# Graph attention edge stage: gamma, beta, x and the square leave GpSimd's arithmetic

## What was changed

GpSimd no longer does arithmetic in the edge stage. ScalarE squares. VectorE multiplies by gamma and writes the product to `y`, which no longer holds x. The output rows are first filled with beta by a DMA, then x is added to them by a DMA from DRAM to DRAM, and then `y` by four DMAs from SBUF, all additions issued by GpSimd. The first gamma of a batch waits until the additions of the batch before have ended. ScalarE's window is put in another order: the deviation of head n-2 is taken at the second comparison of head n's window, where before that of n-1 stood at the window's end; the PSUM copies are moved; and comparisons wait for the masks of each half, no longer for all of `other`. VectorE's scaling moves to the end of the window's first turn.

```diff
...
-                def add_to_y(n):
-
-                    h = n % HEADS
-                    pool.wait_ge(scale_done, done(n))
-                    nc.gpsimd.tensor_tensor(scaled[:], scaled[:], row_of_head(gamma_b, h), ALU.mult
-                                            ).then_inc(gamma_done, 1)
-                    if h == 0:
-                        pool.wait_ge(x_loaded, 16 * done(n // HEADS))
-                    cols = y[:, :, h * HEAD_DIM:(h + 1) * HEAD_DIM]
-                    pool.wait_ge(gamma_done, done(n))
-                    nc.gpsimd.tensor_tensor(cols, cols, scaled[:], ALU.add).then_inc(y_added, 1)
-                    pool.wait_ge(y_added, done(n))
-                    nc.gpsimd.tensor_tensor(cols, cols, row_of_head(beta_b, h), ALU.add
-                                            ).then_inc(y_done, 1)
+                def add_x(b):
+
+                    rows = slice(b * span, (b + 1) * span)
+                    pool.wait_ge(filled, 16 * done(b))
+                    nc.gpsimd.dma_start(out_rows[rows, :], x_rows[rows, :], accum_op=ALU.add,
+                                        max_dma_last_dim=8192).then_inc(x_added, 16)
+
+                def add_y(b):
+
+                    pool.wait_ge(y_done, done(HEADS * b + HEADS - 1))
+                    pool.wait_ge(x_added, 16 * (b + 1))
+                    for first in range(0, tiles, tiles // 4):
+                        rows = slice(b * span + first * P, b * span + (first + tiles // 4) * P)
+                        nc.gpsimd.dma_start(in_pairs(out_rows[rows, :]),
+                                            tile_pairs(y[:, first:first + tiles // 4, :]),
+                                            accum_op=ALU.add).then_inc(y_added, 16)
 
                 for n in range(heads):
                     if n > 0:
-                        add_to_y(n - 1)
+                        pool.wait_ge(centred, done(n - 1))
                     if n + CASTS_AHEAD < units:
                         cast_unit(nc, pool, adj_rows, edge_dram, edge_cast, n + CASTS_AHEAD, n % 2)
-                    pool.wait_ge(centred, done(n))
-                    nc.gpsimd.tensor_tensor(scaled[:], o[:], o[:], ALU.mult).then_inc(squared, 1)
-                add_to_y(heads - 1)
+                    if n % HEADS == 0:
+                        add_x(n // HEADS)
+                    if n % HEADS == 1 and n > 1:
+                        add_y(n // HEADS - 1)
+                add_y(batches - 1)
+                pool.wait_ge(y_added, 64 * batches)
 
             @block.sync
             def _(sp):
...
                     sums = hsum_dram[bass.ds(b, 1), :].rearrange("o (l h e) -> o h l e", l=2, h=HEADS)
                     sp.dma_start(lone[q][:, 1, :, :], sums[:, h, :, :]).then_inc(uv_loaded[q], 16)
 
-                def load_x(b):
-                    sp.dma_start(tile_pairs(y[:]), batch_rows(x_rows, b)).then_inc(x_loaded, 16)
+                def fill(b):
+
+                    row = beta.rearrange("h e -> (h e)").rearrange("(o n) -> o n", o=1)
+                    sp.dma_start(out_rows[bass.ds(b * span, span), :], row.to_broadcast([span, DIM])
+                                 ).then_inc(filled, 16)
 
                 def load_h(b):
                     sp.dma_start(tile_pairs(h_own[:]), batch_rows(h_dram, b)).then_inc(h_loaded, 16)
-
-                def store_y(b):
-                    wait_apart(sp, y_done, done(HEADS * b + HEADS - 1), passed)
-                    sp.dma_start(batch_rows(out_rows, b), tile_pairs(y[:])).then_inc(y_stored, 16)
 
                 def head_window(b, h, last):
 
...
                     if h == 0 and not is_first(b):
                         wait_apart(sp, h_used, done(n - 1), passed)
                         load_h(b)
-                    if h == 1 and not is_first(b):
-                        store_y(b - 1)
-                        wait_apart(sp, y_stored, 16 * (b + START), passed)
-                        load_x(b)
+                    if h == 1 and not last:
+                        wait_apart(sp, x_added, 16 * (b + 1), passed)
+                        fill(b + 1)
                     if h == HEADS - 1 and not last:
                         for u in range(slots):
                             wait_apart(sp, others_done, done(halves * (slots * n + u) + halves - 1), passed)
...
                 load_uv(0, 0, 0)
                 load_scores(0, 1, 1)
                 load_h(0)
-                load_x(0)
+                fill(0)
                 for h in range(HEADS):
                     head_window(0, h, False)
                 with sp.Fori(1, batches - 1) as b:
...
                         head_window(b, h, False)
                 for h in range(HEADS):
                     head_window(batches - 1, h, True)
-                store_y(batches - 1)
-                sp.wait_ge(y_stored, 16 * (START + batches))
+                sp.wait_ge(filled, 16 * (START + batches))
 
             @block.scalar
             def _(act):
...
                     if j == 0:
                         act.wait_ge(s_loaded[q], 16 * done(n // 2))
                         act.wait_ge(neg_ready, done(n))
-                        act.wait_ge(others_done, done(halves * slots * (n - 1) - 1))
+                    if j % half_tiles == 0:
+                        act.wait_ge(masks_done, done(halves * slots * (n - 1) - halves + j // half_tiles))
                     one = nc.scalar.activation(of_node(bits[q][:].bitcast(I8), j), s_row[q][:], ACT.Sign,
                                                scale=-1.0, bias=neg_now[q][:, j:j + 1])
                     if j % 4 == 3:
...
                     nc.scalar.activation(v_part[u % 2][:], m_ps[u % 2][:, :, COLS:2 * COLS], ACT.Copy
                                          ).then_inc(v_copied, 1)
 
+                def square(n):
+                    act.wait_ge(centred, done(n))
+                    nc.scalar.activation(scaled[:], o[:], ACT.Square).then_inc(squared, 1)
+
                 def head_deviation(n):
                     act.wait_ge(var_done, done(n))
                     nc.scalar.activation(stat[:, 2, :], stat[:, 1, :], ACT.Sqrt, bias=eps[:, 1:2],
...
                     n, q = HEADS * b + h, (h + 1) % 2
                     first = isinstance(b, int) and b == 0 and h == 0
                     more = not (last and h == HEADS - 1)
+                    first_two = isinstance(b, int) and b == 0 and h <= 1
                     p = slots * n
-                    if not first:
-                        copy_v(p - 2, slots - 2)
                     if more:
                         take_neg(b + (h + 1) // HEADS, (h + 1) % HEADS, n + 1)
                     for j in range(tiles):
                         if more:
                             compare(n + 1, q, j)
-                        if j == 4 and not first:
+                        if j == 1 and not first_two:
+                            head_deviation(n - 2)
+                        if j == 3 and not first:
                             copy_v(p - 1, slots - 1)
-                        if j == 9:
-                            copy_v(p, 0)
-                        if j == 14:
-                            copy_v(p + 1, 1)
-                    if not first:
-                        head_deviation(n - 1)
+                        if j in (7, 11, 15):
+                            copy_v(p + j // 4 - 1, j // 4 - 1)
+                        if j == 13 and not first:
+                            square(n - 1)
 
                 take_neg(0, 0, 0)
                 for j in range(half_tiles):
...
                                                    in1=over(stat[:, 3, :]), op0=ALU.mult,
                                                    op1=ALU.mult).then_inc(scale_done, 1)
 
+                def times_gamma(n, b, h):
+                    dve.wait_ge(scale_done, done(n))
+                    if h == 0 and not (isinstance(b, int) and b <= 0):
+                        dve.wait_ge(y_added, 64 * b)
+                    nc.vector.tensor_tensor(y[:, :, h * HEAD_DIM:(h + 1) * HEAD_DIM], scaled[:],
+                                            row_of_head(gamma_b, h), ALU.mult).then_inc(y_done, 1)
+
                 def turn(b, h, u):
 
 
...
                         take_rho(b)
                     if h == 0:
                         dve.wait_ge(at_loaded[u], 16 * done(b))
+                    b2, h2 = b - (h <= 1), (h - 2) % HEADS
                     mask_half(p, n, q, u, 0)
-                    if u == 0 and two_before:
-                        invert_deviation(n - 2)
+                    if u == 1 and two_before:
+                        times_gamma(n - 2, b2, h2)
                     if u >= 2 or before:
                         evacuate(p - 2, bg, ug, hg)
                     mask_half(p, n, q, u, 1)
-                    if u == 0 and two_before:
-                        scale(n - 2)
                     other_half(p, u, 0)
                     if u >= 2 or before:
```

(26 more changed lines are left out.)

## What the kernel has to compute

```python
h = max(layernorm(x), 0)
# per head: h W -> h (b, h, n, 64)
e_src, e_dst = h . a_src[t], h . a_dst[t]
weight = mask * (e_src[:, :, t, :, None] + e_dst[:, :, t, None, :])
weight = leaky_relu(weight, 0.01)
weight = where(adj == 0, -1e9, weight)
attention = softmax(weight)
out = relu(attention @ h + bias) + h
out = (out - out.mean(-1)) / sqrt(out.var(-1) + 1e-6) * gamma + beta
return x + out          # heads side by side in the 256 columns
```

## The kernel as it stood

| | us |
|---|---|
| median of 3 runs (lowest to highest) | 1764.44 (1763.53 to 1764.81) |
| the profiled execution, its own time | 1765.75 |
| its span in the profile | 1763.8 |
| busy over the span: TensorE / VectorE / ScalarE / GpSimd | 1400.8 / 1541.7 / 1265.4 / 640.6 |
| busy in 840 to 1260 us: TensorE / VectorE / ScalarE / GpSimd | 360.81 / 395.29 / 328.20 / 156.66 |
| granted clock of TensorE in 840 to 1260 us | 0.91 |
| share of the 16 DMA engines in 840 to 1260 us | 0.66 |
| GpSimd in 420 to 1720 us: gamma, the sum into y, beta, square, mean of one | 6.371, 2.402, 3.218, 2.808 |

### One profiled run, no edit

One profiled execution on the slowest core, in us unless ns is written; L12 is line 12 of the kernel. 1 busy time (PEld: TensorE's weight loads), 2 busy tenths in 40 slices (PEclk: granted clock), 3 DMA queues, 4 the chain that ended last, 5 costly groups with the idle time before them and its releaser, 6 DMA issues. The chain is left out here.

```text
span 1763.8 us, 44045 instructions
## 1 busy us (share of the span) xinstructions
PE 1400.8 (79%) x17836; PEld 1234.0 (70%) x17836; DVE 1541.7 (87%) x2634; ACT 1265.4 (72%) x1233; POOL 640.6 (36%) x308
## 2 busy tenths in 40 slices
PE   4877777807987888888888888888988888888880
PEld 2444444406887878888888887887888888888880
DVE  3888788946989999999999999999999999999993
ACT  2666667739888888888777788888888888777700
POOL 0344444620144433333333333444433333333343
PEclk9889899958998988999998999988989989999895
DMA  6688798994149575856675495739575742544001
GB/s 134 184 233 262 212 269 232 232 270 179 53 113 174 122 175 103 151 130 166 120 159 137 117 154 139 193 77 187 122 175 103 153 157 90 121 121 146 26 2 48
DMA packets 215630, 262.02 MB, mean 149 GB/s; under 512 B 147144, under 2 KB 147536, under 8 KB 204880
## 3 DMA queue, kind: packets, MB, share of 16 engines
q1 hardware_dynamic: 212880, 225.62, 41.5%
q0 software_dynamic: 2560, 33.56, 18.9%
HBM read 253.12 MB, written 106.70 MB: 204 GB/s over the span
## 5 line engine op out<-in xcount | busy, mean ns | idle before, releaser
L1006 PE MATMUL m_ps<-uv,mask 128*128 128x130 f16 x8192 | 1059.6, 229 | 152.6 <-DVE other L1048 152.6
L1008 PE MATMUL m_ps<-uv,other 128*128 128x130 f16 x8192 | 1059.1, 231 | 1.4 <-issue 1.3
L1006 PEld LDWEIGHTS m_ps<-uv,mask 128*128 128x128 fp8e4 x8192 | 848.1, 104 | 185.5 <-issue 185.5
L935 ACT ACTIVATE bits<-s_row,neg_now 128x2048 int8<-128x2048 f32 x504 | 967.9, 1997 | 10.4 <-DMA s_row<-score_cols 4.4
L1008 PEld LDWEIGHTS m_ps<-uv,other 128*128 128x128 fp8e4 x8192 | 842.8, 103 | 0.0
L1048 DVE TENSOR_TENSOR other<-mask,at 128x1024 int32<-128x1024 int32 x256 | 375.4, 1467 | 0.0
L1042 DVE TENSOR_TENSOR mask<-bits,at 128x1024 int32<-128x1024 int32 x256 | 367.4, 1436 | 5.7 <-ACTq L979 5.7
L828 POOL TENSOR_TENSOR scaled<-scaled,gamma_b 128x1024 f32<-128x1024 f32 x32 | 199.8, 6245 | 313.7 <-DVE scaled L1123 313.7
L845 POOL TENSOR_TENSOR scaled<-o 128x1024 f32<-128x1024 f32 x32 | 89.0, 2780 | 559.4 <-DVE o L1108 559.4
L340 POOL TENSOR_TENSOR tables<-whole,tables 128x520 f16<-128x520 f32 x128 | 154.3, 1208 | 185.6 <-ACT tables L465 184.8
L1065 DVE SCALAR_TENSOR_TENSOR parts<-m_ps,rho_now,v_part 128x130 f32<-128x130 f32 x512 | 142.2, 339 | 86.2 <-ACT v_part L944 85.9
(11 more groups left out here) (77 smaller groups left out, 1094.1 us busy)
## 6 DMA issues: line engine op xcount, KB each, us to landing
uv_rows<-tables SPq DMA_DIRECT2D x32, 1040.0 KB, 8.3
uv<-uv_rows SPq DMA_DIRECT2D x32, 1040.0 KB
edge_pairs<-adj_dram POOLq DMA_DIRECT2D x32, 1024.0 KB, 14.2
s_row<-score_cols SPq DMA_DIRECT2D x32, 1024.0 KB, 7.0
h_rows<-haug SPq DMA_DIRECT2D x8, 2080.0 KB
h_own<-h_rows SPq DMA_DIRECT2D x8, 2080.0 KB, 8.0
xt<-x_dram SPq DMA_DIRECT2D x8, 2048.0 KB, 19.5
y<-x_dram SPq DMA_DIRECT2D x8, 2048.0 KB, 9.5
```

Of the source, the lines that this page charges most:

```text
L935: one = nc.scalar.activation(of_node(bits[q][:].bitcast(I8), j), s_row[q][:], ACT.Sign, scale=-1.0, bias=neg_now[q][:, j:j + 1])
L1006: nc.tensor.matmul(sums[:, it, 0:COLS], tile_of(mask[u % 2], j, it), uv[q][:, j, 0:COLS], start=False, stop=False)
L1008: last = nc.tensor.matmul(sums[:, it, COLS:2 * COLS], tile_of(other[u % 2], j, it), uv[q][:, j, COLS:2 * COLS], start=False, stop=j == til ...
```

## A guess before measuring

The edge stage was bounded by engines needing 33 to 36 us a head, taken as 37.5 because they share buffers. The sum: 1764 - 117 (engines) + 35 (boundary waits) = 1682 us, range 1635 to 1740 us.

## Measured

Change in run time: +8.7%.

The changed kernel takes 1918.2 us (median of 4 runs, 1917.41 to 1921.12) against 1764.62 us for the kernel before: 1.0867 times as long, 95% interval 1.0842 to 1.0892. The profiled execution has a span of 1919.3 us.

A forecast was written before the change was run, and what follows sets the result against it.

The forecast's parts named there:

- The gain on the engines, forecast as 117 us: Edge stage, from about 420 us on: 3.7 us less a head for 31.5 heads, 117 us in all.
- The stretching of VectorE's byte operations: Edge stage: mask and byte operations at 1.44 and 1.48 us fall to 1.22 without GpSimd's arithmetic, returning 3.9 us a head.
- ScalarE's 263.2 us of idling before the deviation: Edge stage: ScalarE waits for the variance, 8.5 us a head; asking for the deviation a head later removes this.
- VectorE's wait for `v_part`: Edge stage: ScalarE's late copy of the PSUM holds VectorE back 82.6 us, 2.8 us a head.
- 37.5 us a head instead of 41.2: Edge stage: each engine needs 33 to 36 us a head; because they share buffers, 37.5 was taken.
- Five us of wait at each boundary, 35 us in all: Seven batch boundaries: next gamma waits for additions of y, started about 25 us before need; 5 us each, 35 in all.
- the cast, counted as 14.2 us ahead in the queue: Batch boundaries: the additions of y start behind a cast of adjacency that takes 14.2 us to land.
- The tail stays about the same: End of the kernel: no change in time was counted.
- The strongest way to the other side: Boundaries: additions take some 60 us, VectorE held over 20 us more each, near 1830 us; slower by over 0.2%: 0.10.

## Looking back

### Why the prediction was wrong

**The main cause.** The kernel went from 1764.6 to 1918.2 us because VectorE stands still before the first gamma of seven of the eight batches, 231.2 us in all, until the one buffer `y` has been added to the output. A quarter of the additions lands in 5.5 to 6 us when neither fill nor cast runs beside it. They are late above all because the fill of the next batch's output with beta is in flight beside them and takes 45 us. Its source is one 1 KB row of DRAM, read 2048 times. With beta's copy in SBUF as the source, and the same 1 KB pieces written in another order of rows, the fill lands in 8.8 us, the wait is 124.9 us and the kernel takes 1772.5 us, 146 us less. That the bytes written weren't the trouble was shown by leaving the fill out: 1774.8 us, no better.

The fill is half of the loss. The kernel with the engines' half of the change alone, its output path replaced by one plain store of y a batch, took 1631.1 us, so the whole output path costs 287 us. 146 of them are the slow fill; the other 141 stay with the quick one, as 124.9 us of wait and 15 us more at the end of the kernel. So with the quick fill too the time is 90 us over the forecast 1682 and outside its range.

**The gain on the engines, forecast as 117 us: right, and 15 us too small.** The kernel with the engines' half alone, which leaves out x and beta, gained 132 us. The stretching of VectorE's byte operations was put down to GpSimd's arithmetic; without it they fell from 1.44 and 1.48 us to 1.22 each. ScalarE's 263.2 us of idling before the deviation went to nothing, and VectorE's wait for `v_part` from 82.6 to 42.3 us. The forecast was 37.5 us a head instead of 41.2. Measured were 37.6 us a head (36.1 within a batch, 6 more at its end). The Trainium skill, "SBUF — State Buffer", section "SBUF: two separate sides", says that VectorE and GpSimd share one pair of SBUF ports as an exclusive lock, which a VectorE operation with two SBUF inputs can lose to GpSimd. The trace agrees so far: beside GpSimd's gamma and additions single byte operations took about 3.4 us, as this one of the kernel before, and without them all take 1.22. GpSimd's own gamma, 6.4 us on average, took 2.3 us at the end of the kernel before, where VectorE stood still.

```profile
1027.86 3.37 DVE L1048 TENSOR_TENSOR other<-mask,at 128x1024 int32<-128x1024 int32 x1
```

**Five us of wait at each boundary, 35 us in all: the step that failed.** It was 33 us on average. Three parts of it were wrong. First, the sum never named the fill, so it stood at nothing. The only 2 MB write in the profile before, the store of y, takes 19.9 us; the fill takes 45, and its source is of a kind of which that profile has no row. When it began during the additions, in the run that issued it a head later, it stretched quarters from under 6 to 11.5 and 26.6 us. Second, the additions start later than assumed: 15.7 us before gamma would run (1027.5 against 1043.2), not 25. GpSimd first waits for the centring of the next head, though `y` is complete at 1008.3, some 19 us before the first addition goes out. Together with quarters that go out one after another, 24 us in all, that gives the 8.6 us at the last boundary, where neither fill nor cast is about. Third, the cast, counted as 14.2 us ahead in the queue, does delay the first quarter: with the quick fill it takes 16.6 us and the wait is 20 to 22 us at the five boundaries that have a cast.

**"The tail stays about the same": it grew.** VectorE's idle time before its last reduction, the wait for the output, rose from 15.2 to 24.4 us. VectorE's timeline, before and after:

```profile
1751.45 2.29 DVE L1208 TENSOR_REDUCE byte<-any_edge 128x1 f32<-128x2048 uint8 x1 [15.19 <-PEq L810]
```

```profile
1906.15 2.29 DVE L1226 TENSOR_REDUCE byte<-any_edge 128x1 f32<-128x2048 uint8 x1 [24.39 <-PEq L810]
```

Four quarters one after another take longer than the plain store, whose 2 MB landed in 7.4 us at the end of the kernel before.

**The strongest way to the other side had the right place and the wrong agent.** It let additions in DRAM be three times as slow as a store, for 1830 us. Boundaries did hold VectorE for over 20 us more than counted, but an addition by itself was not slow; what ran beside it was.

The account closes on the profiled spans. The plain-store kernel (1625.5 us) and the changed one (1919.3) differ by 293.8 us: 231.2 of wait before gamma, 16.5 in the tail (24.4 against 7.9 of idling), 8.8 by a later start of VectorE's first comparison (390.3 against 381.5), 27.1 in the first batch (205.5 us from that start to the second batch's first wait, against 178.4), 9 in two waits for TensorE and ScalarE ahead of the sixth boundary, and 1 elsewhere. With the fill from SBUF the same stretch of the first batch takes 177.8 us and the two waits are absent, so those 36 us are the slow fill's too.

The Trainium skill, "DMA: Bandwidth & Descriptors", section "Queues, rings and completion order", says that each DMA engine takes turns between its queues, a packet at a time. By that the fill on SyncE's queue and the additions on GpSimd's share the same engines though they were issued by different ones, and the trace agrees in that additions are stretched from 5.5 to 27 us while the fill is in flight. No run shows the turns themselves.

Two things stay open. Why the quarters go out one at a time wasn't tried: each is issued when the one before has landed, and the profile names only "issue". And why the fill from DRAM is slow wasn't tried either. It isn't the additions: with none in flight, in the first batch of the run that issued it a head later, it took 35.0 us. Nor is it DRAM as a source as such: the plain copy of x, 2 MB from DRAM to DRAM in 8 KB pieces, landed in 11.0 us in the last batch, where no cast ran. What is left is the one place read over and over (a guess), pieces of 1 KB read from DRAM, or the order of the rows; what is shown is that the fill from SBUF, which changes all three, removes it.

### What to carry to other kernels

Before moving work from an engine to DMAs, look at the source of each transfer as well as at its bytes: filling DRAM from one repeated row of DRAM took five times as long as from a copy in SBUF (45.2 against 8.8 us), and the additions beside it waited. Where one buffer is handed to a chain of DMAs and needed again, count from the moment of the first issue, with all that is in flight then, to the moment of need, and issue as soon as the buffer is complete. Here that would start the additions 19 us sooner, about as much as the 20 to 22 us of wait that are left with the quick fill; this is an estimate, and no run tried it. A change of two halves is best timed by halves: here one gained 7%, in a kernel that leaves out x and beta, and the other hid it.

### What the hardware showed that was not expected

- The same 2 MB in the same 1 KB pieces: 45 us from one DRAM row, 8.8 us from SBUF (medians). Where no cast was issued beside it, the fill from DRAM took 34 to 37 us.
- Additions of 512 KB from SBUF to DRAM land in 5.4 to 5.9 us (medians) one at a time on GpSimd's queue, so 24 us for 2 MB; two such quarters were never in flight together.
- Adding x from DRAM to DRAM takes 28 us for 2 MB beside a cast and the load of `h_own`, the plain copy 23.2 us. In the last batch, without a cast, they took 15.6 and 11.0 us.
- The load of `h_own`, in flight at the same time as that addition, went from 8.0 to 28.5 us, and VectorE never waited for it. With no addition or copy of x it still took 18.6 us.
